# Output projection, residual and normalisation of three full attentions placed at the end of the attention block, in two groups of four tiles

## The chip, the cores and the metric

The kernel runs on the 8 cores of one Trainium2 chip. No core talks to another: each has its own program and its own share of the work, and cores 0 to 3 and 4 to 7 lie on the two dies. The time of a run is that of its slowest core, in device microseconds. The time given for a kernel is the median of its runs. A profile is one more execution of the same program; its trace here is, where nothing else is said, that of core 1, the slowest of that execution.

## The reference, cut to what matters

The program is a stack of four layers. Each layer is an attention and a second part, and each of the two is added to its input and normalised. Three of the four attentions are full ones (layers 0, 1 and 2); the fourth works in windows.

```python
x = L0_attn_x                                       # (batch 2, 1024 rows, 128)
x = layernorm(x + L0_attn(x))   # 16 heads, relative bias, no causal mask, biases on q, k, v and out
x = layernorm(x + L0_ffn(x))    # local transformer, 2 layers
x = layernorm(x + L1_attn(x))   # 16 heads, causal
x = layernorm(x + L1_ffn(x))    # spectral mixing
x = layernorm(x + L2_attn(x))   # 16 query heads, 4 key/value heads, causal, two of four nodes per row
x = layernorm(x + L2_ffn(x))    # mixture of 8 experts, 2 taken
x = layernorm(x + L3_attn(x))   # windows
x = layernorm(x + L3_ffn(x))    # local transformer, 6 layers

def attention_end(o, wo, bo, x):    # what this change is about
    y = x + o @ wo + bo             # o: the heads' outputs side by side; bo only in layer 0
    m = y.mean(-1, keepdims=True)
    return (y - m) / sqrt(y.var(-1, keepdims=True) + 1e-5)
```

All of it is in float32.

## The kernel before

Four cores share a batch row, and up to the third layer every core computes the whole row of 1024 tokens, as 8 tiles of 128. Two copies of the state live in SBUF through the whole program: `S.x_tok`, tokens on partitions (8 tiles of 128x128), and `S.xT`, features on partitions.

A full attention has two or three phases: projections (or routing), `attention_phase`, and `heads_finish_phase`.

`attention_phase` goes through pairs of heads, and for each pair through jobs, one for each head of the pair and query tile. Tiles are taken in `tile_order`: 0 to 7 in layer 0; 0, 7, 1, 6, 2, 5, 3, 4 in layer 1; 0, 1, 6, 7, 2, 3, 4, 5 in layer 2, where `slots` is 2 and two jobs share a product ("duo"). In each job TensorE makes scores, VectorE adds mask or bias and takes the extreme, ScalarE takes the exponential, VectorE scales, TensorE transposes (`turn`), ScalarE copies the result out, TensorE multiplies with the values (`product`, line 691, or `duo_product`, line 710), and VectorE moves the product into `OT` (`evacuate`, line 832, or `duo_evacuate`, line 844). Jobs overlap, up to four ahead. In layers 0 and 1 `OT` has 4 stacks of 4 heads, each stack 128 rows; in layer 2 it has 16 stacks, the even tile of a pair in the lower 64 rows and the odd tile in the upper 64. A tile of `OT` is complete when the last head's job for it has been evacuated. The output weights (`w_out`) are loaded by SyncE at the end of its list (line 574). PSUM has 8 banks: 0 to 3 take scores, 4 and 5 the transposes, 6 and 7 the products.

`heads_finish_phase` follows as a phase of its own (lines 873 to 926). TensorE multiplies `OT` by the output weights for all 8 tiles: 4 matmuls per tile, and one more with a row of ones for the bias of layer 0 (lines 903, 907), or in layer 2 for each pair of tiles 16 times two matmuls of 64 rows (line 897). In layers 0 and 1 VectorE adds the first four tiles to `S.x_tok` while TensorE goes on, and then the other four; in layer 2 both adds wait for all tiles (line 924). A float32 matmul stands in the trace as two records. Then `Normaliser.rows` does all 8 tiles at once:

```python
for t in range(self.nt):
    dve.bn_stats(self.stats[:, t, :], self.r[:, t, :])                    # line 150
for t in range(self.nt):
    dve.bn_aggr(self.mv[:, t, :], self.stats[:, t, :])                    # line 153
dve.tensor_copy(self.var[:], self.mv[:, :, 1])                            # line 155
dve.tensor_tensor(self.r[:], self.r[:], mean, ALU.subtract)               # line 156, 128x1024
rsqrt(dve, self.var[:], self.rstd[:], self.tmp[:], EPS)                   # 11 small steps, lines 64 to 78
dve.tensor_tensor(x_tok, self.r[:], rstd, ALU.mult)                       # line 159, 128x1024
```

with a drain between dependent steps. After it TensorE transposes the 8 tiles of `S.x_tok` (line 127) and ScalarE copies them into `S.xT`, 512 columns at a time (line 135).

## Time and profile before

| what | us |
|---|---|
| median of 3 runs | 2548.43 (2548.30 to 2551.72) |
| profiled execution | 2550.53 |
| its span on core 1, the slowest | 2548.7 |
| span of the other cores | 2528.3 to 2547.3 |
| TensorE busy (matmul) | 2053.8 |
| VectorE busy | 1716.8 |
| ScalarE busy | 1574.9 |
| GpSimd busy | 783.3 |

The span runs from the first instruction of a core to its last; the time of the execution is a little longer. A busy share is a mean over all phases. For one phase the timeline is read: a line is an instruction, or several of one kind in a row, with its start and its length in microseconds, its engine, its line in the kernel, what it writes and reads, and in brackets how long the engine had stood idle before it and what ended that. The granted clock is a share of TensorE's full 2.4 GHz.

### The profile page before, as it was taken

The page shows a single profiled execution, that of the slowest core. Times are in us where ns is not written, and L with a number is a line of the kernel's source. Part 1 is how long each engine was busy: PE and PEld are TensorE (multiplying, and loading weights), DVE is VectorE, ACT ScalarE, POOL GpSimd, SP SyncE. Part 2 cuts the span into 40 slices and gives each one's busy share as a digit, 9 for nine tenths or more (in the row PEclk, how much of TensorE's full clock was granted, in tenths as well). Part 3 has the DMA queues.
Part 4 walks back from the last instruction along what each step waited for, and adds up shares of the span by engine and source line. Part 5 has one row for each costly group of instructions (what it writes and reads, how often), then busy time and mean ns, then how long its engine had stood idle before and what let it go on. Part 6 is the DMA issues. An engine that isn't in the chain of part 4 may idle for free. (4 is left out here: it accounts for less than half of the span.)

```text
span 2548.7 us, 50863 instructions; the slowest of 8 cores (2528.3 to 2548.7 us)
## 1 busy us (share of the span) xinstructions
PE 2053.8 (81%) x17812; PEld 1349.1 (53%) x17812; DVE 1716.8 (67%) x4862; ACT 1574.9 (62%) x3456; POOL 783.3 (31%) x800
## 2 busy tenths in 40 slices
PE   5999957887389964876999999969656888888886
PEld 2655544555255542663555555547433565656655
DVE  3999946776389936974777777721235776777775
ACT  2999935776288823644777777723214676766764
POOL 1000006653100001004444444200016675766751
PEclk7999988999699976987999999979857998999998
DMA  3212211000100001347555544010002111111100
GB/s 106 76 59 75 62 36 54 18 18 16 56 19 18 20 8 41 118 131 161 110 111 109 111 106 101 18 67 1 16 27 89 46 31 54 48 37 48 29 21 9
DMA packets 97875, 145.35 MB, mean 57 GB/s; under 512 B 14236, under 2 KB 65224, under 8 KB 96424
## 3 DMA queue, kind: packets, MB, share of 16 engines
q1 hardware_dynamic: 97368, 141.58, 21.4%
q8 instruction: 145, 2.38, 0.4%
q14 instruction: 106, 0.87, 0.1%
q0 software_dynamic: 256, 0.52, 0.1%
HBM read 103.78 MB, written 24.71 MB: 50 GB/s over the span
## 5 line engine op out<-in xcount | busy, mean ns | idle before, releaser
L656 PE MATMUL l2a_att_ps<-l2a_att_kT,l2a_att_qT 128*128 128x512 f32 (+3 forms) x768 | 291.5, 503 | 28.3 <-DVE l2a_att_qT L779 28.3
L796 DVE CUSTOM_DVE_ANT_0 l2a_att_s<-l2a_att_ps,mask 128x128 f32<-128x128 f32 (+7 forms) x256 | 192.6, 753 | 65.5 <-PE l2a_att_ps L660 41.2
L742 ACT ACTIVATE l2a_att_s<-l2a_att_s,l2a_att_least 128x128 f32<-128x128 f32 (+7 forms) x256 | 195.5, 764 | 34.5 <-DVE l2a_att_least L796 34.5
L656 PEld LDWEIGHTS l2a_att_ps<-l2a_att_kT,l2a_att_qT 128*128 128x128 f32 x768 | 130.3, 193 | 115.8 <-issue 107.6
L1199 PE MATMUL l3f_layers_ps<-l3f_layers_wqkv,l3f_layers_hT 128*128 128x512 f32 x288 | 152.8, 657 | 15.6 <-DMA l3f_layers_wqkv<-in_L_ffn_Wqkv 15.6
L796 DVE CUSTOM_DVE_ANT_0 l0a_att_s<-l0a_att_ps,l0a_att_bias 128x1024 f32<-128x1024 f32 x128 | 155.4, 1215 | 11.2 <-DMA l0a_att_bias<-l0a_vec 11.0
L600 POOL TENSOR_TENSOR l2a_att_kT<-l2a_att_k_raw,l2a_att_k_code 128x512 f32<-128x512 f32 x32 | 37.1, 1160 | 403.0 <-PE l2a_att_ps L660 230.9
L742 ACT ACTIVATE l0a_att_s<-l0a_att_s,l0a_att_least 128x1024 f32<-128x1024 f32 x128 | 148.6, 1161 | 17.2 <-DVE l0a_att_least L796 17.1
L820 DVE SCALAR_TENSOR_TENSOR l2a_att_s<-l2a_att_s,l2a_att_factor 128x128 f32<-128x128 f32 (+7 forms) x128 | 114.2, 893 | 58.3 <-ACT l2a_att_s L754 58.3
L674 PEld LDWEIGHTS l0a_att_ps<-ident,l0a_att_s 128*128 128x128 f32 x1024 | 110.9, 141 | 69.9 <-DVE l0a_att_s L817 67.0
L674 PE MATMUL l0a_att_ps<-ident,l0a_att_s 128*128 128x128 f32 x1024 | 140.5, 281 | 9.1 <-DVE l0a_att_s L817 2.6
L748 ACT ACTIVATE l2a_att_pT<-l2a_att_ps 128x512 f32<-128x512 f32 (+1 forms) x192 | 93.2, 486 | 86.5 <-PE l2a_att_ps L674 85.4
L748 ACT ACTIVATE l0a_att_pT<-l0a_att_ps 128x512 f32<-128x512 f32 x256 | 140.2, 604 | 9.1 <-PE l0a_att_ps L674 3.7
L1431 DVE CUSTOM_DVE_ANT_0 l3f_layers_s<-l3f_layers_ps,l3f_layers_mask,l3f_layers_rn 128x128 f32<-128x128 f32 x384 | 107.8, 345 | 46.7 <-issue 45.2
L1379 ACT ACTIVATE l3f_layers_s<-l3f_layers_s,l3f_layers_low 128x128 f32<-128x128 f32 x384 | 117.5, 388 | 24.7 <-DVE l3f_layers_low L1431 24.7
L754 ACT ACTIVATE l2a_att_s<-l2a_att_s,l2a_att_factor 128x128 f32<-128x128 f32 (+7 forms) x128 | 98.6, 770 | 32.5 <-DVE l2a_att_factor L807 29.2
L742 ACT ACTIVATE l1a_att_s<-l1a_att_s,l1a_att_least 128x128 f32<-128x128 f32 (+7 forms) x128 | 99.3, 776 | 27.0 <-DVE l1a_att_least L796 26.1
L674 PE MATMUL l2a_att_ps<-ident,l2a_att_s 128*128 128x128 f32 x576 | 105.1, 293 | 5.3 <-DVE l2a_att_s L820 5.3
L817 DVE TENSOR_SCALAR l0a_att_s<-l0a_att_s,l0a_att_factor 128x1024 f32<-128x1024 f32 x128 | 96.4, 753 | 12.6 <-issue 0.4
L796 DVE CUSTOM_DVE_ANT_0 l1a_att_s<-l1a_att_ps,mask 128x128 f32<-128x128 f32 (+7 forms) x128 | 95.6, 747 | 9.2 <-PE l1a_att_ps L656 9.1
L674 PE MATMUL l1a_att_ps<-ident,l1a_att_s 128*128 128x128 f32 x576 | 89.6, 283 | 13.9 <-DVE l1a_att_s L817 11.7
L748 ACT ACTIVATE l1a_att_pT<-l1a_att_ps 128x128 f32<-128x128 f32 (+2 forms) x192 | 87.3, 489 | 21.8 <-PE l1a_att_ps L674 21.6
(529 smaller groups left out, 5535.0 us busy)
## 6 DMA issues: line engine op xcount, KB each, us to landing
l2a_att_q_raw<-l2a_q SPq DMA_DIRECT2D x32, 512.0 KB
l0a_att_bias<-l0a_vec SPq DMA_DIRECT2D x16, 960.0 KB
l3f_layers_wqkv<-in_L_ffn_Wqkv SPq DMA_DIRECT2D x6, 1536.0 KB, 9.0
l2a_q<-l2a_route_q_stage SPq DMA_DIRECT2D x8, 1024.0 KB, 5.3
l2a_k<-l2a_route_k_stage SPq DMA_DIRECT2D x8, 1024.0 KB, 5.3
l2a_att_k_raw<-l2a_k SPq DMA_DIRECT2D x16, 512.0 KB
l2a_att_k_raw<-l2a_k SPq DMA_DIRECT2D x32, 256.0 KB
l2a_att_k_code<-l2a_code SPq DMA_DIRECT2D x32, 256.0 KB
```

What stands on the lines that cost most here:

```text
L600: pool.tensor_tensor(kT[b][:, at], k_raw[:, 0, at], k_code[:, 0, at], ALU.mult)
L656: mm = pe.matmul(banks[:, bank, 0:m], qT[b][:, at:at + P], kT[b][:, j:j + m], start=True, stop=(slots == 1))
L674: mm = pe.transpose(turn_bank(use)[:, j * P:(j + 1) * P], s[:, n % BUFS, 0, kt * P:(kt + 1) * P], S.ident[:])
L742: act.activation(x, x, ACT.Exp, bias=least[:, n % BUFS, slot:slot + 1], scale=-1.0, accum_out=total[:, n % BUFS, slot:slot + 1]).then_inc( ...
L748: act.activation(into, source, ACT.Copy).then_inc(pT_ready[i], 1)
L754: act.activation(x, x, ACT.Copy, scale=factor[:, n % BUFS, 0:1]).then_inc(scaled, 1)
L796: dve.tensor_tensor_reduce(s[:, n % BUFS, part, 0:n_keys], source, add, 1.0, 3.0e38, ALU.add, ALU.min, least[:, n % BUFS, part:part + 1]). ...
L817: dve.tensor_scalar(p[0], p[0], factor[:, at, 0:1], None, ALU.mult).then_inc(combined, 1)
L820: dve.scalar_tensor_tensor(out=p[0], in0=p[1], scalar=factor[:, at, 1:2], in1=p[0], op0=ALU.mult, op1=ALU.add).then_inc(combined, 1)
L1199: mm = pe.matmul(out, hT[m % 2][:], wqkv_sb[l % 2][:, col:col + BANK], start=True, stop=True)
L1379: act.activation(p, p, ACT.Exp, bias=low[:, x // 2 % 2, 4 * (x % 2) + j:4 * (x % 2) + j + 1], scale=-1.0).then_inc(p_ready, 1)
L1431: dve.tensor_tensor_reduce(s[:, x % 2, j, :], ps[:, 2 + j % 2, j // 2 * P:(j // 2 + 1) * P], mask[:, min(n % TILES, 1), :], rn[p][:, 0, h: ...
```

## The change

`heads_finish_phase` is removed, and `attention_phase` does its work at the end of its own block, in two groups of four tiles. The groups are the first four and the last four of `tile_order`: tiles 0 to 3 and 4 to 7 in layer 0; 0, 1, 6, 7 and 2 to 5 in layers 1 and 2. TensorE's list goes on, after the last product, with the projection of the first group and then of the second, each tile behind a wait for its evacuation, into banks 0 and 1 (0 to 3 in layer 2). VectorE's list goes on, after the last evacuation, with one chain for each group: the add, statistics, aggregates, inverse root, and four `tensor_scalar` that subtract the mean and multiply by the inverse root in one instruction, 128x128 each, where there were two `tensor_tensor` of 128x1024. TensorE transposes each group into bank 4 or 5 when its rows are ready, and ScalarE copies it into `S.xT`, in one piece or, where a group's tiles lie in two runs, in two. The bias of layer 0 is loaded by SyncE ahead of the output weights. The call sites no longer call the removed phase. In the diff the removed function's body is left out.

```diff
--- before.py
+++ after.py
@@ -394,7 +394,7 @@
     return (32, 4) if D <= 32 else (P // 2, 1)
 
 
-def attention_phase(nc, S, name, heads, kv_heads, D, slots, causal, operands, v_sb, OT, w_out, mask=None, bias_rows=None, slot_weight=None):
+def attention_phase(nc, S, name, heads, kv_heads, D, slots, causal, operands, v_sb, OT, w_out, mask=None, bias_rows=None, slot_weight=None, out_bias=None):
 
 
 
@@ -487,6 +487,12 @@
         turned, pT_ready, factored = sem("turned"), [sem("pT_ready0"), sem("pT_ready1")], sem("factored")
         multiplied, evacuated = sem("multiplied"), sem("evacuated")
         w_loaded = sem("w_loaded")
+        GROUP_RUNS = [[(0, 2), (6, 2)], [(2, 4)]] if causal else [[(0, 4)], [(4, 4)]]
+        GROUP_TILES = [[first + i for first, n in runs for i in range(n)] for runs in GROUP_RUNS]
+        x_bias, r = sb("x_bias", [1, E]), sb("r", [P, 4, E])
+        stats, mv = sb("stats", [P, 4, 6]), sb("mv", [P, 4, 2])
+        var, rstd, rtmp = (sb(what, [P, 4]) for what in ("var", "rstd", "rtmp"))
+        x_bias_loaded, acc_done, x_ready, x_turned = (sem(what) for what in ("x_bias_loaded", "acc_done", "x_ready", "x_turned"))
         block = ctx.enter_context(nc.Block())
         parts = NP3 if slots == 1 else 0
         n_dma = 2 * parts
@@ -567,6 +573,8 @@
                         row = bias_rows[h, :]
                         sp.dma_start(bias[b][:], bass.AP(row.tensor, row.offset, [[1, P], [1, BIAS_COLS]])).then_inc(bias_ready[b], 16)
 
+            if out_bias is not None:
+                sp.dma_start(x_bias[:], out_bias.unsqueeze(0)).then_inc(x_bias_loaded, 16)
             w, w_dram = w_out
             w_copies = GROUPS if slots == 1 else 2
             rows = w_dram.rearrange("(h d) e -> d h e", h=OT.shape[1])
@@ -731,6 +739,36 @@
             else:
                 product(LAST - 1)
 
+            w, stacks = w_out[0], OT.shape[1]
+            pe.wait_ge(w_loaded, 16 * (GROUPS if slots == 1 else 2))
+            pe.wait_ge(unit_read, slots * LAST)
+            if out_bias is not None:
+                pe.wait_ge(x_bias_loaded, 16)
+            for i in range(0, NT, slots):
+                tile = tile_order[i]
+                g, c = i // 4, GROUP_TILES[i // 4].index(tile)
+                if slots == 1:
+                    pe.wait_ge(evacuated, LAST - NT + i + 1)
+                    acc = ps[:, g, c * P:(c + 1) * P]
+                    for h in range(stacks):
+                        mm = pe.matmul(acc, OT[:, h, tile * P:(tile + 1) * P], w[:, h, :], start=(h == 0), stop=(h == stacks - 1 and out_bias is None))
+                    if out_bias is not None:
+                        mm = pe.matmul(acc, S.ones[0:1, :], x_bias[:], start=False, stop=True)
+                else:
+                    pe.wait_ge(evacuated, (LAST - NT + i) // 2 + 1)
+                    at = slice(tile // 2 * P, (tile // 2 + 1) * P)
+                    for h in range(stacks):
+                        for odd in range(2):
+                            rows = slice(odd * P // 2, (odd + 1) * P // 2)
+                            mm = pe.matmul(ps[:, 2 * g + odd, c // 2 * P:(c // 2 + 1) * P], OT[rows, h, at], w[rows, h, :], start=(h == 0), stop=(h == stacks - 1))
+                if i % 4 == 4 - slots:
+                    mm.then_inc(acc_done, 1)
+            for g, tiles in enumerate(GROUP_TILES):
+                pe.wait_ge(x_ready, g + 1)
+                for j, tile in enumerate(tiles):
+                    mm = pe.transpose(ps[:, 2 * UNITS + g, j * P:(j + 1) * P], S.x_tok[:, tile, :], S.ident[:])
+                mm.then_inc(x_turned, 1)
+
         @block.scalar
         def _(act):
             def exp(n, its=range(slots)):
@@ -765,6 +803,12 @@
                     copy_out(n, i)
                 if slots > 1 and n + 2 < LAST:
                     scale(n + 2)
+            for g, runs in enumerate(GROUP_RUNS):
+                act.wait_ge(x_turned, g + 1)
+                at = 0
+                for first, n in runs:
+                    act.activation(S.xT[:, 1 + first * P:1 + (first + n) * P], ps[:, 2 * UNITS + g, at:at + n * P], ACT.Copy)
+                    at += n * P
 
         @block.vector
         def _(dve):
@@ -871,59 +915,32 @@
                         lowest(n + AHEAD, 1)
                 duo_evacuate(LAST // 2 - 1)
 
-
-def heads_finish_phase(nc, S, name, OT, w, bias_dram, halves=False):
...
+            for g, runs in enumerate(GROUP_RUNS):
                 dve.wait_ge(acc_done, g + 1)
-                tiles = slice(g, NT, 2) if halves else slice(4 * g, 4 * g + 4)
-                dve.tensor_tensor(norm.r[:, tiles, :], ps[:, g, :].rearrange("p (t d) -> p t d", t=4), S.x_tok[:, tiles, :], ALU.add)
-            dve.drain()
-            norm.rows(dve, S.x_tok[:])
+                at = 0
+                for first, n in runs:
+                    for i in range(0, n, 4 // slots if slots > 1 else n):
+                        k = min(n, 4 // slots) if slots > 1 else n
+                        if slots == 1:
+                            source = ps[:, g, at * P:(at + k) * P].rearrange("p (t d) -> p t d", t=k)
+                        else:
+                            source = ps[:, 2 * g:2 * g + 2, at // 2 * P:(at // 2 + 1) * P]
+                        dve.tensor_tensor(r[:, at:at + k, :], source, S.x_tok[:, first + i:first + i + k, :], ALU.add)
+                        at += k
+                dve.drain()
+                for j in range(4):
+                    dve.bn_stats(stats[:, j, :], r[:, j, :])
+                dve.drain()
+                for j in range(4):
+                    dve.bn_aggr(mv[:, j, :], stats[:, j, :])
+                dve.drain()
+                dve.tensor_copy(var[:], mv[:, :, 1])
+                dve.drain()
+                rsqrt(dve, var[:], rstd[:], rtmp[:], EPS)
+                for j, tile in enumerate(GROUP_TILES[g]):
+                    last = dve.tensor_scalar(S.x_tok[:, tile, :], r[:, j, :], mv[:, j, 0:1], rstd[:, j:j + 1], ALU.subtract, ALU.mult)
+                last.then_inc(x_ready, 1)
+                dve.drain()
 
 
 def local_transformer_phase(nc, S, name, nt, depth, heads, window, wqkv, q_scale, k_scale, wo, w1, w2, vecs, rope, band):
@@ -2248,8 +2265,8 @@
             buckets = (a["bucket_rows"], rel_bias, vec) if rel_bias is not None else None
             head_projection_phase(nc, S, f"{name}_proj", *weights[:3], biases and biases[:3], v_sb, q_parts, k_parts, heads, buckets)
             mask = S.mask if rel_bias is None else None
-            attention_phase(nc, S, f"{name}_att", heads, heads, E // heads, 1, rel_bias is None, (q_parts, k_parts), v_sb, OT, (w_out, weights[3]), mask, vec)
-        heads_finish_phase(nc, S, f"{name}_end", OT, w_out, biases and biases[3])
+            attention_phase(nc, S, f"{name}_att", heads, heads, E // heads, 1, rel_bias is None, (q_parts, k_parts), v_sb, OT, (w_out, weights[3]), mask, vec,
+                            out_bias=biases and biases[3])
 
 
 def local_transformer(nc, S, name, a, prefix, nt, depth, heads, window, weights, out=None):
@@ -2274,7 +2291,6 @@
         w_out = ctx.enter_context(nc.sbuf_tensor(f"{name}_w_out", [P, heads, E], F32))
         attention_phase(nc, S, f"{name}_att", heads, kv_heads, D, slots, True, (q_dram, node_dram, k_dram, code_dram, q_code_dram), v_sb, OT, (w_out, weights[4]), S.mask,
                         slot_weight=lambda h: slot_weight[:, :, :, h:h + 1].rearrange("p t s o -> p t (s o)"))
-        heads_finish_phase(nc, S, f"{name}_end", OT, w_out, None, halves=True)
 
 
 # ---- launch on eight cores; the inputs as they come, and arrays that depend on the shapes alone ----
```

## Rows read from the trace of the kernel before

**Rows 1.** The page, busy time of each engine, share of the span, instructions.

```profile
PE 2053.8 (81%) x17812; PEld 1349.1 (53%) x17812; DVE 1716.8 (67%) x4862; ACT 1574.9 (62%) x3456; POOL 783.3 (31%) x800
```

**Rows 2.** Timeline, core 1, second attention's end: start, length (us), engine, line, operation.

```profile
907.17 0.60 PE L691 MATMUL l1a_att_ps<-l1a_att_pT,l1a_att_v 128*32 128x128 f32 x10 [0.31 <-ACT l1a_att_pT L748]
...
908.95 7.38 PE L903 MATMUL l1a_end_ps<-l1a_w_out,l1a_OT 128*128 128x128 f32 x64 [1.18 <-PEq L49]
912.79 0.69 DVE L924 TENSOR_TENSOR l1a_end_r<-l1a_end_ps,x_tok 128x512 f32<-128x512 f32 x1 [4.70 <-PE l1a_end_ps L903]
916.37 0.69 DVE L924 TENSOR_TENSOR l1a_end_r<-l1a_end_ps,x_tok 128x512 f32<-128x512 f32 x1 [2.88 <-PE l1a_end_ps L903]
917.14 1.65 DVE L150 BATCH_NORM_STATS2 l1a_end_stats<-l1a_end_r 128x6 f32<-128x128 f32 x8
918.86 0.64 DVE L153 BATCH_NORM_AGGREGATE l1a_end_mv<-l1a_end_stats 128x2 f32<-128x6 f32 x8
919.58 0.17 DVE L155 COPY l1a_end_var<-l1a_end_mv 128x8 f32<-128x8 f32 x1
...
920.96 0.17 DVE L64 TENSOR_SCALAR l1a_end_var<-l1a_end_var 128x8 f32<-128x8 f32 x1
...
923.63 1.23 DVE L159 TENSOR_TENSOR x_tok<-l1a_end_r,l1a_end_rstd 128x1024 f32<-128x1024 f32 x1
...
926.06 0.60 ACT L135 ACTIVATE xT<-l1a_end_ps 128x512 f32<-128x512 f32 x1 [18.86 <-PE l1a_end_ps L127]
926.91 0.60 ACT L135 ACTIVATE xT<-l1a_end_ps 128x512 f32<-128x512 f32 x1 [0.25 <-PE l1a_end_ps L127]
```

**Rows 3.** Timeline, core 1, first attention's end.

```profile
341.82 1.23 PE L691 MATMUL l0a_att_ps<-l0a_att_pT,l0a_att_v 128*32 128x128 f32 x32
...
344.28 1.13 PE L903 MATMUL l0a_end_ps<-l0a_w_out,l0a_OT 128*128 128x128 f32 x8 [1.23 <-PEq L49]
...
350.58 0.69 DVE L924 TENSOR_TENSOR l0a_end_r<-l0a_end_ps,x_tok 128x512 f32<-128x512 f32 x1 [7.17 <-PE l0a_end_ps L907]
...
356.59 0.69 DVE L924 TENSOR_TENSOR l0a_end_r<-l0a_end_ps,x_tok 128x512 f32<-128x512 f32 x1 [5.32 <-PE l0a_end_ps L907]
...
364.20 1.23 DVE L159 TENSOR_TENSOR x_tok<-l0a_end_r,l0a_end_rstd 128x1024 f32<-128x1024 f32 x1
...
367.49 0.60 ACT L135 ACTIVATE xT<-l0a_end_ps 128x512 f32<-128x512 f32 x1 [0.26 <-PE l0a_end_ps L127]
```

**Rows 4.** Timeline, core 1, third attention's end.

```profile
1665.96 2.02 PE L710 MATMUL l2a_att_ps<-l2a_att_pT,l2a_v 128*64 128x128 f32 x22
...
1669.20 14.56 PE L897 MATMUL l2a_end_ps<-l2a_w_out,l2a_OT 64*128 64x128 f32 x256 [1.23 <-PEq L49]
1683.80 1.29 DVE L924 TENSOR_TENSOR l2a_end_r<-l2a_end_ps,x_tok 128x512 f32<-128x512 f32 x2 [15.49 <-PE l2a_end_ps L897]
...
1691.67 1.23 DVE L159 TENSOR_TENSOR x_tok<-l2a_end_r,l2a_end_rstd 128x1024 f32<-128x1024 f32 x1
...
1694.96 0.60 ACT L135 ACTIVATE xT<-l2a_end_ps 128x512 f32<-128x512 f32 x1 [0.25 <-PE l2a_end_ps L127]
```

**Rows 5.** Groups by form, VectorE, core 1: busy us, mean ns | idle before.

```profile
L1467 DVE TENSOR_TENSOR l3f_layers_o<-l3f_layers_ps,l3f_layers_inv 128x256 f32<-128x256 f32 x96 | 40.8, 425 | 7.2
...
L1474 DVE TENSOR_SCALAR l3f_layers_hn<-l3f_layers_ps,l3f_layers_mv,l3f_layers_rstd 128x128 f32<-128x128 f32 x24 | 9.6, 402 | 0.0
...
L817 DVE TENSOR_SCALAR l1a_att_s<-l1a_att_s,l1a_att_factor 128x128 f32<-128x128 f32 x16 | 4.6, 287 | 1.5
```

**Rows 6.** By tile, core 1, first projection: duration ns min/median/max, first and last start.

```profile
L903 PE MATMUL l0a_end_ps<-l0a_w_out,l0a_OT x64: 275/275/377, 344.3 to 355.9; 128*128 128x128 f32 x64
```

**Rows 7.** By tile, core 3, the same projection.

```profile
L903 PE MATMUL l0a_end_ps<-l0a_w_out,l0a_OT x64: 275/421/582, 343.6 to 363.0; 128*128 128x128 f32 x64
```

**Rows 8.** Windows, core 3: stretch, length, busy (x) by engine, granted clock, DMA.

```profile
351.00:354.00 3.00, 3.00 (x14) 2.55 (x13) 0.69 (x1) 0.00 (x0) 0.00 (x0) 0.50 0.00 0
```

**Rows 9.** By tile, core 1, loads of the first output weights on SyncE's queue.

```profile
L574 SPq DMA_DIRECT2D l0a_w_out<-in_L_attn_wo x4: 427/429/429, 302.3 to 303.8; - x4
```

39 lines of the change are left out of this document (removed).

## The prediction

> **What bounds the kernel now.** I read the page's busy shares first, then the three ends of the full attentions as timelines on core 1 (the slowest), then prices by form, then the same stretch on other cores.
>
> TensorE is busy for 81% of the span and VectorE for 67% [rows 1], but those are means over many stages. The change touches three short stretches in which one engine works at a time. The timeline of the second attention's end shows the order [rows 2]: the last value product of the attention ends on TensorE at 907.17 + 0.60 = 907.77; the block ends, and the next block's first projection matmul starts at 908.95; VectorE adds the residual of tiles 0 to 3 at 912.79 and of tiles 4 to 7 at 916.37, and normalises all eight tiles until 923.63 + 1.23 = 924.86; TensorE turns them and ScalarE copies the second half out by 926.91 + 0.60 = 927.51. So this end lasts 927.51 - 907.77 = 19.7 us. The first attention's goes from 341.82 + 1.23 = 343.05 to 367.49 + 0.60 = 368.09, 25.0 us [rows 3]; the third's from 1665.96 + 2.02 = 1667.98 to 1694.96 + 0.60 = 1695.56, 27.6 us [rows 4]. Together 72.4 us, 2.8% of the span, are all the change can reach. The next phase starts behind a barrier, so whatever a tail loses arrives whole at the end of the program.
>
> **The change part by part.**
>
> *The block boundary goes.* The projection now stands behind the last product in TensorE's own program. Its first group needs tiles whose sums VectorE copied several jobs earlier, so it can start as that product ends: 908.95 - 907.77 = 1.18 us sooner in the second attention, 344.28 - 343.05 = 1.23 in the first, 1669.20 - 1667.98 = 1.22 in the third. The last evacuations now run beside the first group. The added waits for the weights, the bias and the read scores are long satisfied: SyncE issues the output weights at 302.3 to 303.8, some 40 us ahead [rows 9], and the bias, whose issue is moved ahead of them past no other wait, is one more DMA there. TensorE has nothing queued behind those waits but this work. I count nothing for them, and nothing for the bias load that no longer follows the boundary.
>
> *The DVE chain is cut in two.* What used to be one chain for eight tiles becomes two for four. Steps of the old one from its last add [rows 2]: add and drain 917.14 - 916.37 = 0.77; eight statistics 1.72; eight aggregates 0.72; the copy of the variances with the subtraction 920.96 - 919.58 = 1.38; eleven small steps of the inverse root 923.63 - 920.96 = 2.67 (0.243 each); the last multiplication 1.23. In sum 8.49.
> A new group: add 0.77; four statistics and four aggregates at half plus about 0.09 each for latency that does not halve (my estimate), 0.95 and 0.45; the copy alone at one small step, 0.24; the inverse root again 2.67, as its steps are too short for their width to matter; and four tensor_scalar of 128x128 with two per-partition scalars. No row has that form. From below there is the one with one scalar from SBUF at 287 ns, from above the one with two scalars that reads PSUM at 402 ns [rows 5]: four are 0.8 (overlapped) to 1.6 us. I take 1.0, near the former, because source and destination lie in SBUF. Sum 6.08. Where the add is two of 256 columns (one group of the second attention, both of the third), the 425 ns row of that width [rows 5] bounds the extra by 2 x 0.425 - 0.69 = 0.16; I take 0.10, so 6.18. About 0.08 of drain lies between the groups.
>
> *What hides what.* VectorE's first chain now runs beside TensorE's second half of the projection, and TensorE's first four transposes with ScalarE's copies run beside VectorE's second chain. After the second chain only four transposes and one 512-wide copy are left: in the old tail the first copy ended at 926.06 + 0.60, 1.80 after the rows were ready, the second 2.65 after [rows 2].
>
> Second attention: add at 912.79 - 1.18 = 911.61; first group ready 917.79. TensorE's second half has been done since about 915.2, so VectorE sets the end: second group ready 917.87 + 6.08 = 923.95, end 925.75. Gain 1.8.
> First attention: add at 350.58 - 1.23 = 349.35; ready 355.43. TensorE's second half is there at 356.59 - 1.23 = 355.36, as good as together with VectorE. Second group ready 355.51 + 6.08 = 361.59, end 363.39. Gain 4.7.
> Third: the projection takes 1683.80 - 1669.20 = 14.60 [rows 4], half of it 7.30, so the first add is at 1675.28 and the first group ready at 1681.46, ahead of TensorE's second half at 1667.98 + 14.60 = 1682.58. Second group ready 1688.76, end 1690.56. Gain 5.0.
>
> Sum 11.5 us. The profiled execution took 2550.53 us, so it becomes 2539.0; it lies 2.1 us above the median 2548.43, from which I take 2537.0. With the cheap ends (scalings 0.8, statistics exactly half) the three gain 13.2; with the dear ones (1.6, two adds at 0.16) a group costs some 0.66 more, twice in the first two attentions and once in the third, and 8.2 are left.
>
> A rule that speaks against the change: VectorE goes from 31 instructions behind the last add's start to 25 or 26 per group, twice. The Trainium skill, page "VectorE: DVE Perf Modes", section "Rules for kernel authors", says of chained DVE operations to keep the count of operations down. Priced by count, at 8.49 / 31 = 0.274 each [rows 2], a group costs 6.85 or 7.1, the gains are 0.1, 3.2 and 4.1, and the sum is 7.4 in place of 11.5.
>
> **The rivals.**
>
> *Each operation keeps its mean price* (0.274 us, as if the small steps were typical). For it: eleven of the new operations per group are the dependent small ones. Against it: those cost 0.243, and statistics and aggregates 0.09 to 0.2. Time: 2548.43 - 7.4 = 2541.0. It is also where the dear ends of the sum lie.
>
> *The low clock leaves the first projection.* On core 1 its 64 matmul records last 275 ns in the middle [rows 6]. On core 3 they last 421 ns and run from 343.6 to 363.0 [rows 7], at a granted clock of 0.50, the 1.2 GHz level, though TensorE is busy throughout [rows 8]; cores 4 and 6 repeat core 3. The fall follows the idle boundary, which goes. If it goes with it, three of eight cores gain (363.0 - 343.6) - (355.9 - 344.3) = 7.8 more. The slowest core of the profiled execution has no such loss, so this comes through only in part, at most by the mean 3/8 x 7.8 = 2.9: 2534.1. The Trainium skill, page "TensorE: Matmul & The Clock Gate", section "HAM oscillation — how this bites in real kernels", says that idle gaps between bursts of matmuls put the clock back to its low level; core 3 agrees, core 1, with the same gap, does not.
>
> *The low clock lands on the slowest core* (the slower side). Nothing in the change forbids it: the tail of the attention, with its short products, is still ahead of the projection, and TensorE now stands idle between the two groups of transposes. Price: in the first attention 7.8 more for the projection, of which little is hidden: second half at 363.2, ready 369.2, end 371.0, 2.9 later than before. In the third, 14.60 x 19.4 / 11.6 = 24.4: half two at 1692.4, end 1700.4, 4.8 later. In the second, 7.42 x 19.4 / 11.6 = 12.4, end about 0.5 later. In one attention it eats that gain and most of another: the first alone, 2.9 - 1.8 - 5.0 = -3.9, 2544.5. It decides once the first and third fall together on the core that ends last: 2.9 + 4.8 - 1.8 = +5.9, 2554.3. Against it: core 1 keeps the full clock in all eight tiles after a gap that is longer than any now ahead of the projection.
>
> *The groups don't overlap.* If the first add waited for the whole projection, two chains of 6.1 would stand in line behind it: from 915.2, 355.4 and 1682.6 the ends would lie 1.7, 1.3 and 1.3 us later than before, slower by 4.3 (2552.7). The code signals after the first group's last matmul and waits for that count, so I give it nothing.
>
> **How the numbers follow.** Forecast 0.63 (2537.0, its own range 2535 to 2540); mean price 0.13 (2541); low clock gone 0.13 (2534); one projection on the slowest core in the low clock 0.08 (2544.5); two of them 0.03 (2554). The range 2530 to 2544 leaves out the last two, and a little of the second; it reaches 4 us below 2534 and as far above 2540 because the slowest of eight cores shifts by some 3 us between the runs shown (2548.30 to 2551.72). A measurement here can tell about 0.2%, 5.1 us: below 2543.3 is faster, which holds the first three cases but 0.02 of the second, 0.87; within 0.2%, 0.10; slower 0.03.
>
> **What would show it.** Right: the first matmul of each projection within 0.2 us of the last product; the first add 6.3, 3.8 and 7.3 us after it in the three attentions; a chain of 6.1 us from add to the last scaling, twice, with no wait for TensorE between them in the second attention and about 1.1 us in the third; the last copy 1.8 after the last scaling; ends of 20.3, 18.0 and 22.6 us in place of 25.0, 19.7 and 27.6. Wrong: four scalings above 1.6 us, waits ahead of the first projection matmul, 421 ns matmuls in the projections of the slowest core, or a following phase that starts its first DMA later behind the last copy than before.

## The result, and the profile after

The changed kernel takes 2532.99 us, median of four runs (2531.53 to 2535.62), beside 2550.07 for the kernel before in the same job (2548.30 to 2552.49): a ratio of 0.9923, 95% interval 0.9901 to 0.9945. It is faster by 17.1 us, where 11.4 were forecast. The profiled execution took 2532.89 us, with a span of 2530.9 us on core 5, the slowest; the mean span over the eight cores fell from 2541.0 to 2524.5. In some runs of the later jobs the cores of one die show a lower granted clock throughout and the run is some per cent longer; times and ratios here are of the other runs.

The page of the kernel after, busy time by engine:

```profile
PE 2040.8 (81%) x17812; PEld 1343.3 (53%) x17812; DVE 1723.7 (68%) x4919; ACT 1575.1 (62%) x3458; POOL 786.0 (31%) x800
```

Beside [rows 1] TensorE has the same number of matmuls, and VectorE does 57 instructions more for 6.9 us more. So the time was not saved by doing less.

The first attention's end, timeline of core 5 (start, length in us, engine, line, operation; in brackets the idle time ahead and what ended it):

```profile
342.18 1.23 PE L699 MATMUL l0a_att_ps<-l0a_att_pT,l0a_att_v 128*32 128x128 f32 x32
343.35 1.16 PE L754 MATMUL l0a_att_ps<-l0a_w_out,l0a_OT 128*128 128x128 f32 x8
343.49 0.29 DVE L876 TENSOR_TENSOR l0a_OT<-l0a_att_ps,l0a_OT 128x128 f32<-128x128 f32 x1 [0.30 <-PE l0a_att_ps L699]
...
349.46 0.69 DVE L928 TENSOR_TENSOR l0a_att_r<-l0a_att_ps,x_tok 128x512 f32<-128x512 f32 x1 [5.68 <-PE l0a_att_ps L756]
...
352.47 0.17 DVE L68 TENSOR_SCALAR l0a_att_rstd<-l0a_att_var 128x4 int32<-128x4 int32 x1 [0.42 <-issue]
...
354.86 1.11 DVE L941 TENSOR_SCALAR x_tok<-l0a_att_r,l0a_att_mv,l0a_att_rstd 128x128 f32<-128x128 f32 x4
...
356.07 0.69 DVE L928 TENSOR_TENSOR l0a_att_r<-l0a_att_ps,x_tok 128x512 f32<-128x512 f32 x1
...
361.11 1.12 DVE L941 TENSOR_SCALAR x_tok<-l0a_att_r,l0a_att_mv,l0a_att_rstd 128x128 f32<-128x128 f32 x4
...
363.43 0.60 ACT L810 ACTIVATE xT<-l0a_att_ps 128x512 f32<-128x512 f32 x1 [6.11 <-PE l0a_att_ps L769]
...
364.86 0.35 SPq L1090 DMA_DIRECT2D l0f_layers_rope<-in_rope  x1
```

The last product ends at 343.41, and the first projection matmul (L754) starts as it does, where 1.23 us lay between them [rows 3]. The last evacuation (L876) runs beside it. The second add (356.07) has no idle time ahead of it: TensorE's second half is done, and VectorE goes from chain to chain. The end is at 364.03, 20.6 us after the last product.

The second attention's end, same view and core:

```profile
897.66 0.60 PE L699 MATMUL l1a_att_ps<-l1a_att_pT,l1a_att_v 128*32 128x128 f32 x10 [0.31 <-ACT l1a_att_pT L786]
898.19 7.41 PE L754 MATMUL l1a_att_ps<-l1a_w_out,l1a_OT 128*128 128x128 f32 x64
...
902.07 0.76 DVE L928 TENSOR_TENSOR l1a_att_r<-l1a_att_ps,x_tok 128x256 f32<-128x256 f32 x2 [3.48 <-PE l1a_att_ps L754]
...
907.17 1.11 DVE L941 TENSOR_SCALAR x_tok<-l1a_att_r,l1a_att_mv,l1a_att_rstd 128x128 f32<-128x128 f32 x4
...
908.38 0.69 DVE L928 TENSOR_TENSOR l1a_att_r<-l1a_att_ps,x_tok 128x512 f32<-128x512 f32 x1
...
912.58 0.16 DVE L76 TENSOR_TENSOR l1a_att_rtmp<-l1a_att_rtmp,l1a_att_var 128x4 f32<-128x4 f32 x1 [0.43 <-issue]
...
913.77 1.12 DVE L941 TENSOR_SCALAR x_tok<-l1a_att_r,l1a_att_mv,l1a_att_rstd 128x128 f32<-128x128 f32 x4
...
916.09 0.60 ACT L810 ACTIVATE xT<-l1a_att_ps 128x512 f32<-128x512 f32 x1 [6.40 <-PE l1a_att_ps L769]
...
917.49 0.35 SPq L1581 DMA_DIRECT2D l1f_m_w<-in_L_ffn_w_freq_real  x1
```

Here the end is 916.69 - 898.26 = 18.4 us. The projection was over at 905.6 and VectorE worked until 914.89: two chains in a row, one of them 0.43 us longer by an idle time that nothing in the profile ends ("issue").

The third attention's end, same view, core 1:

```profile
1657.00 2.06 PE L718 MATMUL l2a_att_ps<-l2a_att_pT,l2a_v 128*64 128x128 f32 x22
1658.99 14.56 PE L763 MATMUL l2a_att_ps<-l2a_w_out,l2a_OT 64*128 64x128 f32 x256
...
1666.46 0.76 DVE L928 TENSOR_TENSOR l2a_att_r<-l2a_att_ps,x_tok 128x256 f32<-128x256 f32 x2 [7.06 <-PE l2a_att_ps L763]
...
1673.60 0.76 DVE L928 TENSOR_TENSOR l2a_att_r<-l2a_att_ps,x_tok 128x256 f32<-128x256 f32 x2 [0.91 <-PE l2a_att_ps L763]
...
1681.04 0.60 ACT L810 ACTIVATE xT<-l2a_att_ps 128x512 f32<-128x512 f32 x1 [6.20 <-PE l2a_att_ps L769]
...
1682.49 0.37 SPq L1971 DMA_DIRECT2D l2f_wr<-in_L_ffn_Wr  x1
```

Only here does VectorE wait for TensorE between its chains (0.91 us). The end is 1681.64 - 1659.06 = 22.6 us.

These ends are 4.4, 1.3 and 5.0 us shorter than before. Counted from the start of the last evacuation to the next phase's first DMA, which also holds the barrier behind them, the three stretches are 21.4, 19.2 and 23.4 us where they were 26.1, 20.4 and 28.2, on cores whose TensorE kept the full clock in the projection (undisturbed cores from here on): 4.7 + 1.2 + 4.8 = 10.7 us. That is the direct effect. About 6 us of the 17.1 are not in it.

One part of the surplus on the mean core stands in the records of core 3, by tile (ns: shortest, median, longest; first and last start):

```profile
L754 PE MATMUL l0a_att_ps<-l0a_w_out,l0a_OT x64: 275/275/377, 343.4 to 354.8; 128*128 128x128 f32 x64
```

In the kernel before this core ran the same projection at 421 ns a matmul [rows 7] and a granted clock of 0.50 [rows 8], and cores 4 and 6 did likewise: their first stretch took 34.4 us. After the change no core does.

### The profile page after: what moved, and what is told of

It reads as the page before. It is cut to its first block and busy times, and to the rows that moved or that the text cites. A ratio compares the mean times of both kernels' runs of the same rounds, so it can differ in the third digit from the quotient of the medians.

```text
span 2530.9 us, 50905 instructions; the slowest of 8 cores (2515.7 to 2530.9 us)
## 1 busy us (share of the span) xinstructions
PE 2040.8 (81%) x17812; PEld 1343.3 (53%) x17812; DVE 1723.7 (68%) x4919; ACT 1575.1 (62%) x3458; POOL 786.0 (31%) x800
## 5 line engine op out<-in xcount | busy, mean ns | idle before, releaser
L780 ACT ACTIVATE l0a_att_s<-l0a_att_s,l0a_att_least 128x1024 f32<-128x1024 f32 x128 | 148.5, 1160 | 18.5 <-DVE l0a_att_least L840 18.4
L682 PE MATMUL l1a_att_ps<-ident,l1a_att_s 128*128 128x128 f32 x576 | 89.8, 284 | 13.8 <-DVE l1a_att_s L861 11.5
```

Source lines behind the costliest of these rows:

```text
L682: mm = pe.transpose(turn_bank(use)[:, j * P:(j + 1) * P], s[:, n % BUFS, 0, kt * P:(kt + 1) * P], S.ident[:])
L780: act.activation(x, x, ACT.Exp, bias=least[:, n % BUFS, slot:slot + 1], scale=-1.0, accum_out=total[:, n % BUFS, slot:slot + 1]).then_inc( ...
```

## The experiments

Theory: the gain is the two named effects (boundary gone, chains beside the projection) and a third, the end of the low clock in the first projection, which the idle boundary had let in. Rivals: that the surplus is the draw of one execution; that it lies in phases which the change does not touch. All stretches below are from the last evacuation to the next phase's first DMA, in the order of the three attentions. The experiments ran in several jobs, so kernels of different jobs are compared by stretches, by mean spans and by ratios to the kernel before in the same job. Where an experiment has one run, its time is that of one execution's slowest core.

**The kernel before, unchanged.** 

> The kernel before, a second profiled execution. The stretch looked at in each attention runs from the start of the last evacuation to the first DMA of the next phase; in the first profile it is 26.1, 20.4 and 28.2 us on undisturbed cores and 34.4 in the first attention on three cores whose projection fell to the low clock. Theory A (the fall belongs to this kernel's idle boundary ahead of a projection): again 1 to 5 of the 8 cores show matmuls of 582 ns and some 34 us in the first attention. Theory B (the fall was a chance of that one execution): no core, or one at most. The local transformer of layer 0, untouched by the change, took 283.4 us on the mean core before and 281.1 after: A layout effect of the program would give 283 again; chance gives anything from 279 to 285.

It took 2553.93 us, with 26.1, 20.4 and 28.2 us again, and 34.5 us in the first on core 4 alone. One core fits both theories of the expectation, so this run alone does not settle whether the fall belongs to the boundary. The number of cores that fall differs between executions: three of eight in one, one in the other. The mean span was 2543.0 us against 2541.0, so the number of falls does not by itself set the time of an execution.

**The move without the split.** The adds of all eight tiles go into one buffer, and one chain of the old form follows them:

```diff
-                        dve.tensor_tensor(r[:, at:at + k, :], source, S.x_tok[:, first + i:first + i + k, :], ALU.add)
+                        dve.tensor_tensor(r[:, first + i:first + i + k, :], source, S.x_tok[:, first + i:first + i + k, :], ALU.add)
...
+            for t in range(NT):
+                dve.bn_stats(stats[:, t, :], r[:, t, :])
...
+            dve.tensor_tensor(r[:], r[:], bcast(mv[:, :, 0], 2, E), ALU.subtract)
+            dve.drain()
+            rsqrt(dve, var[:], rstd[:], rtmp[:], EPS)
+            dve.tensor_tensor(S.x_tok[:], r[:], bcast(rstd[:], 2, E), ALU.mult).then_inc(x_ready, 1)
```

> The end sits in the attention block as in the change, but all eight tiles go through one VectorE chain (one inverse root, 1024-wide subtraction and multiplication). My theory: only the 1.2 us of the boundary are won, by the sums 24.0, 19.3 and 26.6 us for the three stretches, against 26.1, 20.4, 28.2 before and 21.4, 19.2, 23.4 with the change; so the split is worth 2.6 and 3.2 us in the first and third attention and almost nothing in the second. Rival (the split costs what it hides, each extra operation at its mean price): the stretches are within 0.5 us of those of the change, or below. If the idle boundary causes the fall of the clock, no core shows 582 ns matmuls in the first projection.

Measured: 2540.04 us in one run, beside 2550.15 for the kernel before, with a mean span of 2529.0; stretches of 24.1, 19.3 and 26.6 us; no core with the low clock in the first projection. Timeline of core 1, second attention's end:

```profile
902.04 7.41 PE L754 MATMUL l1a_att_ps<-l1a_w_out,l1a_OT 128*128 128x128 f32 x64
...
909.49 0.69 DVE L928 TENSOR_TENSOR l1a_att_r<-l1a_att_ps,x_tok 128x512 f32<-128x512 f32 x1 [2.82 <-PE l1a_att_ps L754]
...
916.73 1.23 DVE L941 TENSOR_TENSOR x_tok<-l1a_att_r,l1a_att_rstd 128x1024 f32<-128x1024 f32 x1
...
921.41 0.35 SPq L1580 DMA_DIRECT2D l1f_m_w<-in_L_ffn_w_freq_real  x1
```

The move alone is worth 2.0, 1.1 and 1.7 us. In the second attention that is all the change has: its one chain starts 2.82 us later than VectorE could, but pays for the small steps once, and its 19.3 us equal the 19.2 of two chains.

**The split without the move.** The end stays a block of its own and gets the change's two groups:

```diff
-            dve.drain()
-            norm.rows(dve, S.x_tok[:])
+                dve.drain()
+                for j in range(4):
+                    dve.bn_stats(stats[:, j, :], r[:, j, :])
...
+                for j, tile in enumerate(GROUP_TILES[g]):
+                    last = dve.tensor_scalar(S.x_tok[:, tile, :], r[:, j, :], mv[:, j, 0:1], rstd[:, j:j + 1], ALU.subtract, ALU.mult)
+                last.then_inc(x_ready, 1)
```

> The two groups of the change, but in a block of their own behind the boundary, as before. My theory: the stretches of the change plus the boundary's 1.2 us, so 22.6, 20.4 and 24.7 us on undisturbed cores. The rival that boundary and split overlap (the first chain would hide the boundary): 21.4 to 22 in the first attention. If the idle boundary causes the fall of the clock, 1 to 5 cores show matmuls of about 580 ns in the first projection and a stretch some 6 to 8 us longer there.

Measured: 2548.86 us in one run, beside 2550.15 for the kernel before, but with a mean span of 2529.2: core 7, the slowest, had the low clock in the first projection and in a part of the third. Undisturbed stretches: 23.1 (22.6 expected), 20.3 and 24.5 us. So the split is worth 3.0, 0.1 and 3.7 us where the boundary stands. In the first attention cores 1, 2, 5 and 7 took 30.7 to 31.5 us instead, and core 2 by tile shows why:

```profile
L907 PE MATMUL l0a_end_ps<-l0a_w_out,l0a_OT x64: 275/421/582, 341.1 to 361.1; 128*128 128x128 f32 x64
```

The low clock is there with the boundary, and the new grouping doesn't keep it out.

**An idle gap put back.** The change, with TensorE held behind the last product until VectorE has cleared a buffer twice:

```diff
+            pe.wait_ge(held, 1)
...
+            dve.memset(r[:], 0.0)
+            dve.drain()
+            dve.memset(r[:], 0.0).then_inc(held, 1)
+            dve.drain()
```

> The change with one thing added: TensorE waits ahead of each projection for VectorE, which after its last evacuation writes two memsets of 512 columns; no boundary is there, only the idle stretch of about 1.5 us. Each stretch grows by about 1.5 us: 22.9, 20.7 and 25.0. If idle time ahead of the projection is what lets the clock fall, 1 to 5 of the 8 cores show matmuls of about 580 ns in the first projection again. If it is the block boundary as such, or the program's layout, or the bias load that TensorE met behind it, no core does.

Measured: 2547.09 us in one run, mean span 2535.3. TensorE stood idle ahead of the projections for 1.8 to 1.9 us, longer than the 1.5 expected and the 1.2 of the boundary. Undisturbed stretches 23.2, 21.1 and 25.3 us; and the first took 30.8 to 31.3 us on cores 1, 3, 4, 5 and 6. Of core 1, the first matmuls behind the gap (the trace names the wait only "issue" here, and in the second attention the second memset), two rows by tile, and its window in the first projection (stretch, length, busy us of PE, PEld, DVE, ACT, POOL, granted clock):

```profile
343.62 1.13 PE L756 MATMUL l0a_att_ps<-l0a_w_out,l0a_OT 128*128 128x128 f32 x8 [1.81 <-issue]
...
L756 PE MATMUL l0a_att_ps<-l0a_w_out,l0a_OT x64: 275/421/582, 343.6 to 362.7; 128*128 128x128 f32 x64
L756 PE MATMUL l1a_att_ps<-l1a_w_out,l1a_OT x64: 275/275/552, 905.5 to 914.1; 128*128 128x128 f32 x64
...
347.00:352.00 5.00, 5.00 (x20) 4.25 (x19) 0.00 (x0) 0.00 (x0) 0.00 (x0) 0.50 0.00 0
```

The 421 ns matmuls and the 0.50 are back, in code that differs from the change's by a wait and two memsets on VectorE. So the fall needs no block boundary; an idle gap is enough. It even reached the second attention, where six cores fell for a part of the projection (8.9 to 9.0 us in place of 7.4). Counting core executions of all kernels in the first projection: behind the 1.2 us of the boundary the clock fell in 9 of 32, behind this longer gap in 5 of 8, and without a gap in 0 of 48. The Trainium skill, page "TensorE: Matmul & The Clock Gate", section "HAM oscillation — how this bites in real kernels", ties the fall to idle gaps between bursts of matmuls, in an example whose gaps are waits for DMA and longer than these; the counts agree with it as a chance for each execution, not as a certainty.

The third attention sets a limit to this. There a part of the projection ran at the low clock on 2 of 40 core executions with a gap (core 3 of the first profile: 29.8 us in place of 28.2) and on 3 of 48 without one, all three of the change. Two rows of core 4 of the changed kernel, the projection by tile and a window ahead of it:

```profile
L763 PE MATMUL l2a_att_ps<-l2a_w_out,l2a_OT x256: 272/272/580, 1657.5 to 1672.4; 64*128 64x128 f32 x128
...
1655.00:1657.40 2.40, 2.40 (x21) 2.17 (x18) 0.00 (x0) 0.00 (x0) 0.00 (x0) 0.50 0.00 0
```

The clock was already at 0.50 among the attention's last products, 5 to 7 us ahead of the projection in all five cases, so the gap did not bring these falls and its removal does not keep them out.

**The change, unchanged.** 

> The change, a second time. If the fall of the clock in the first projection needs the idle stretch, again no core shows matmuls of 580 ns there, and the stretches are 21.4, 19.2 and 23.4 on every undisturbed core. The local transformer of layer 0 again takes 278 to 279 us from its weights to its end, against 281 in both profiles of before, if that difference belongs to the program and not to the execution; 280 to 282 if it was chance. The time is within 3 us of 2533.

> The change, timed in more rounds on the same chip: 14 to 19 us under before, a ratio of 0.9925 to 0.9945; its direct part, 10.8 us by the stretches, is the least that is to be expected. No fall of the clock in the first projection on any core.

Stretches of 21.4, 19.2 and 23.4 us in both (23.9 in the third on one core), with no fall in the first projection in sixteen core executions; mean spans 2522.4 and 2521.7 us. The first took 2539.33 and 2544.59 us, not within 3 us of 2533 as expected, beside 2548.87 to 2566.80 for the kernel before in that job. The second, timed in five rounds, gave a ratio of 0.991 (0.9881 to 0.994), a little below the 0.9925 to 0.9945 expected. The surplus is no draw of one execution.

**VectorE's stream shifted.** Some of the surplus lies in phases that the change leaves alone. The local transformer behind the first attention, from the load of its weights to the first add of its end, takes 281.1 and 280.9 us in two executions of before (mean of cores), and 278.6, 277.7 and 277.8 in three of the change; its normalisation takes 13.06 twice, and then 12.71 three times. Their code is the same; what differs is their place in the instruction streams. So the kernel before was run with VectorE's stream alone moved, by 80 empty instructions in an idle stretch of the first phase:

```diff
             dve.memset(S.xT[:], 0.0).then_inc(zeroed, 1)
+            for _ in range(80):
+                dve.drain()
```

> The kernel before, with 80 drains added to VectorE's list in the first phase, where VectorE stands idle; no later phase is changed in what it does, only the place of VectorE's instructions in its stream moves. If the shifts in untouched phases come from where VectorE's short stalls fall in its instruction stream, phases that no edit touches change their length by some tenths of a us each, the local transformer of layer 0 by up to 4 us (281.0 in both profiles of before), and the normalisation behind it moves off 13.06. If they come from something else (the end's own work, TensorE's clock behind it, data), all of them stay as before within 0.1 us (13.06, 24.98 to 25.25) and the local transformer stays at 281.

The local transformer took 276.9 us and the normalisation 12.71; the one run 2546.22 us, its mean span 2534.3 against 2541.0 and 2543.0. The three stretches stayed at 25.7, 20.6 and 28.2 us, with one fall in the first and a short one in the second (22.2 us on core 7). The other kernels agree: the same phase took 276.6 us with the two groups behind the boundary, 277.7 with the idle gap and 277.9 with the move alone. Of all kernels here only the one before has 281. VectorE's timeline on core 1, first in the kernel before:

```profile
359.44 0.64 DVE L153 BATCH_NORM_AGGREGATE l0a_end_mv<-l0a_end_stats 128x2 f32<-128x6 f32 x8 [0.43 <-issue]
...
487.04 0.35 DVE L1431 CUSTOM_DVE_ANT_0 l0f_layers_s<-l0f_layers_ps,l0f_layers_mask,l0f_layers_rn 128x128 f32<-128x128 f32 x1 [0.39 <-issue]
...
502.97 0.35 DVE L1431 CUSTOM_DVE_ANT_0 l0f_layers_s<-l0f_layers_ps,l0f_layers_mask,l0f_layers_rn 128x128 f32<-128x128 f32 x1 [0.74 <-issue]
...
662.26 0.17 DVE L78 SCALAR_TENSOR_TENSOR l0f_end_rstd<-l0f_end_tmp,l0f_end_rstd 128x8 f32<-128x8 f32 x1 [0.43 <-issue]
```

and in the shifted one, the same steps as the last two:

```profile
499.06 0.35 DVE L1433 CUSTOM_DVE_ANT_0 l0f_layers_s<-l0f_layers_ps,l0f_layers_mask,l0f_layers_rn 128x128 f32<-128x128 f32 x1 [0.39 <-issue]
...
655.74 0.17 DVE L78 SCALAR_TENSOR_TENSOR l0f_end_rstd<-l0f_end_tmp,l0f_end_rstd 128x8 f32<-128x8 f32 x1
```

Its first row is a stall in the old chain itself. The idle time with nothing behind it recurs at fixed places: the 0.74 us stands at 54.4, 131.1 and 207.5 us behind the weights' load on core 1 in both executions of before, and is 0.39 in the shifted kernel and in the change. Move the stream, and the stalls fall on other instructions. That they move is shown; what an instruction waits for in them is not, since the trace names only "issue".

Nor do these stalls make up the whole difference. Those over 0.25 us sum to 6.6 us in the phase before, to 5.5 in the shifted kernel and 5.4 in the change. The granted clock differs too: TensorE stood at 0.50 for 63.0 and 64.1 us of the phase in the two executions of before (mean of cores), for 53.3 in the shifted one, and for 57.2, 55.0 and 54.6 in the change. Between cores of one execution, too, the longer phase mostly goes with more time at 0.50, as on cores 3 and 6 of the changed kernel (after the five engines come the granted clock, the DMA share and GB/s):

```profile
367.87:647.93 280.06, 207.90 (x1894) 148.66 (x1895) 175.80 (x596) 179.15 (x432) 141.77 (x159) 0.88 0.12 32
364.86:641.10 276.24, 200.15 (x1894) 142.40 (x1895) 174.81 (x595) 178.92 (x432) 143.81 (x160) 0.92 0.12 32
```

So place alone shortens the phase; whether through the stalls, through the clock or through both stays open.

**A version with the gaps filled.** The change, with the bias added to the residual on GpSimd instead of by eight matmuls, one inverse root for both groups in the first two attentions, and in the third the first pair's first ten heads projected between the last products:

```diff
+                    for t in range(NT):
+                        last = pool.tensor_tensor(S.x_tok[:, t, :], S.x_tok[:, t, :], x_bias[:], ALU.add)
...
+                if slots > 1 and n == LAST - 2:
...
+                    project_pair(tile_order[0], 0, 0, range(EARLY))
...
+                    root(slice(0, NT))
+                    scalings(0)
+                    scalings(1)
```

> Three edits on top of the change, each taken from where its stretch is bound. First attention: the bias is added to the residual on GpSimd while the heads still run, so the eight bias matmuls of 0.41 us leave TensorE's path. First and second attention: both groups keep their add, statistics and aggregates apart, but share one inverse root of eight columns, as VectorE sets the end there. Third: TensorE projects the first ten stacks of the first pair of tiles while it waits for VectorE ahead of the last-but-one transposes, the other six ahead of the last product. My theory: the projection ends 7.4 us after the last evacuation starts, then 7.2 on VectorE, 1.8 for transposes and copy, 0.8 for the boundary: 17.2 us in the first and second attention in place of 21.4 and 19.2; in the third 2.3 (only the ten stacks hidden) to 3.65 us less from the load of the output weights to the next phase, which was 94 to 95. Sum 8.5 to 9.9 us under the change, about 2524. Rival for the third: the early matmuls only push TensorE's last transposes, and nothing is won there (sum 6.2, 2527).

> The kernel with the three further edits again, timed in more rounds, beside the change on the same chip. From the stretches of its first profile (17.8, 17.2 us in the first two attentions, 91.6 from the load of the output weights to the next phase in the third, against 21.4, 19.2 and 94.9 with the change): 3.5 + 2.0 + 3.2 = 8.7 us under the change, some 20 to 25 under before, a ratio of 0.990 to 0.992. If less than 5 us under the change shows, the gain is given back in later phases.

Stretches 17.85, 17.2 and 19.8 us, so 3.5, 2.0 and 3.6 less than the change's. In the third the mark itself moves, as work now stands ahead of the last evacuation; from the load of the output weights to the next phase's first DMA it takes 91.6 us for 94.8, 3.2 less. In sum 8.7. Timeline of core 3, first and third attention:

```profile
355.79 2.14 DVE L940 TENSOR_SCALAR x_tok<-l0a_att_r,l0a_att_mv,l0a_att_rstd 128x128 f32<-128x128 f32 x8
...
359.13 0.60 ACT L825 ACTIVATE xT<-l0a_att_ps 128x512 f32<-128x512 f32 x1 [0.43 <-PE l0a_att_ps L784]
...
361.01 0.35 SPq L1119 DMA_DIRECT2D l0f_layers_rope<-in_rope  x1
...
1646.89 1.61 PE L738 MATMUL l2a_att_ps<-l2a_w_out,l2a_OT 64*128 64x128 f32 x24
1648.43 1.53 PE L724 MATMUL l2a_att_ps<-l2a_att_pT,l2a_v 128*64 128x128 f32 x22
1649.89 10.99 PE L738 MATMUL l2a_att_ps<-l2a_w_out,l2a_OT 64*128 64x128 f32 x192
```

In the first, all eight scalings follow one root (2.14 us), and 1.28 us lie between the last copy (359.73) and the next DMA, where the kernel before had 1.11: that barrier eats a part of what the root saved. In the third the projection is already begun when the last products run, and its unbroken rest is 10.99 us in place of 14.56. A first job gave 2520.09 to 2531.34 us, a ratio of 0.988 (0.9828 to 0.9932) to the kernel before. Timed in five rounds beside the change in the same job: ratios of 0.9881 (0.9853 to 0.991) and 0.991 (0.9881 to 0.994) to the kernel before, medians of 2524.34 and 2533.20 us, fastest runs 7.8 us apart. The two intervals overlap a little; the means of these runs lie 7.3 us apart, and by their scatter (7 and 5 runs) the difference is some 2 to 12 us, which holds the 8.7. The local transformer, 278.0 and 278.5 us, lost none of the change's surplus, but other phases whose code is the same are longer than in the change: the normalisation by 0.3, the second attention's projections by 0.6, the end of the fourth attention by 1.6.

## Why the prediction came out as it did

*The boundary.* Forecast: 1.18 to 1.23 us sooner in each attention. Shown: the first projection matmul starts within 0.1 us of the last product's end, and the added waits cost nothing. Right. But the move alone gave 2.0, 1.1 and 1.7 us, so things that were counted at nothing paid: in the first attention the second add came 1.48 us sooner, not 1.23, mostly as no bias is awaited in the middle of the projection, the barrier behind was 0.28 us and the stall in the old chain some 0.2 us shorter; in the third, where both adds of the old end stood behind the whole projection (1.29 us, [rows 4]), only half of them is left there (0.76).

*The chain of a group.* Forecast 6.08 us, 6.18 with two adds. Of the terms, add 0.77, statistics 0.95, aggregates 0.45 and copy 0.24 were met within 0.01; the root took 2.63; two adds take 0.06 more than one, not 0.10; four scalings of 128x128 take 1.11 us, 340 ns each, where 1.0 was taken from 0.8 to 1.6. Undisturbed chains lasted 6.16 to 6.23 us. What the sum had no term for is the stall: one of 0.42 us in the first attention's first chain, one of 0.43 in the second attention's second chain. VectorE sets the end there, so they count whole.

*What hides what.* Right in all three: no wait for TensorE between the chains in the first two attentions, 0.91 us (1.1 forecast) in the third, and 1.8 us from the last scaling to the last copy's end. The ends came to 20.6, 18.4 and 22.6 us, forecast 20.3, 18.0 and 22.6; the two that come 0.3 and 0.4 late are the two with a stall.

*The barrier behind.* It was taken as unchanged. From the last copy to the next DMA it took 1.11, 0.66 and 0.66 us before, and 0.83, 0.80 and 0.85 after; the sums lie 0.05 us apart. The direct gain is thus 10.7 us for 11.5.

*The low clock.* This rival had 0.13 and was priced at no more than 2.9 us of the slowest core's time, with the mechanism as it turned out for the first projection. On the mean core the price holds: three cores of eight at about 8.3 us each are 3.1 us in that execution. How much of it reaches the time is not shown. Core 1, the slowest of that execution, had no fall; in the second execution the slowest, core 4, had one, and without it core 5 would have ended last, 2.3 us sooner. The step that failed is putting it up as an alternative: the forecast's cause and this one do not exclude each other, and both came.

*The other rivals.* The mean price per operation fell with the scalings and statistics (a group costs 6.2, not 6.85). The low clock on the slowest core came in a small part: in the third attention cores 4 and 5, the latter the slowest of the execution, show matmuls of up to 580 ns and stretches of 24.0 and 23.9 us in place of 23.4. That is 0.6 us where 4.8 was priced. Groups that don't overlap did not come.

*What was not in the working at all.* The phases that the change leaves alone were taken to keep their times. They did not: the local transformer became 2.3 to 3.4 us shorter, its normalisation 0.35, the second attention's projections about 0.75. With 10.7 direct and 3.1 for the clock that makes 17.2 to 18.3, beside 16.5 on the mean span. Between the second profiles of the two kernels the same parts, with one fall, make 16.3 us beside 20.6, so some 4 us of that difference stay unnamed. The parts are of single executions, whose mean spans differ by some 2 to 3 us, and are not a sum to the tenth. The same shortening in the kernel before by 80 empty instructions shows that place alone is enough for it; that it is also what shortened these phases in the change is inferred. So the time came out 4 us below the forecast with two causes beside the direct gain, of which one had a rival's name and the other none. It lies below the forecast's own 2535 to 2540, beside the 2534 of the clock rival, and that it came to lie there is in part luck: where the kernel before happened to place its instructions was in no case's sum.

*The rule on the count of operations.* The rule of the Trainium skill, page "VectorE: DVE Perf Modes", section "Rules for kernel authors", to keep the count of chained operations down, was too dear here when turned into a mean price per operation. But the second attention agrees with it: with a projection of 7.4 us, where the first's takes 11.7, the second set of small steps eats what the overlap hides, and the split is worth 0.1 us there beside 3.0 and 3.7 in the others.

## What to carry to other kernels

Splitting a tail in two pays as long as the engine that follows would otherwise wait: compare half the producer's time with the steps that the split repeats, and share those steps (here the inverse root) where the follower is the bound. A block boundary ahead of a burst of matmuls can cost more than its 1.2 us: in the first attention, on some cores of each execution profiled, the burst behind it ran at half clock. Work put straight behind the last product avoided both there; in the third attention the clock fell ahead of the boundary, and the move did not help. Before crediting an edit with a surplus, compare the phases that it doesn't touch, and run the old kernel with its stream shifted.

## What the runs showed of the hardware

- An idle gap of 1.2 us ahead of the first float32 projection was followed by a fall of TensorE to 1.2 GHz (granted 0.50, 421 ns a matmul for 275) in 9 of 32 core executions, a gap of 1.8 to 1.9 us in 5 of 8, and no gap in 0 of 48. The fall came 1.4 to 2.2 us after the projection's start, and the clock then stayed low to its end, 17.5 to 18.8 us of unbroken matmuls.
- VectorE stands idle for 0.35 to 0.45 us, and sometimes 0.74, at fixed places of its instruction stream, with nothing that the trace names ending it. 80 empty instructions far ahead made a phase of 281 us 4.1 us shorter; 1.1 us of that are such stalls, and TensorE spent 10 us less of the phase at the granted 0.50.
- A tensor_scalar of 128x128 with two per-partition scalars and all operands in SBUF takes 340 ns, and in a row of eight they start 0.26 us apart (2.14 us in all).
